# Cross-attention by pairs of heads with turned scores, sums over the keys split between GpSimd and VectorE

**Trace summary.** The page is one execution under the profiler, slowest core; times in us unless marked ns, Lnnn a source line. Parts: engine busy times, 40 slices in busy tenths (PEclk is TensorE's granted clock), DMA queues, the critical chain, the costliest instruction groups (busy, mean ns, idle before and its releaser), DMA issues. The chain is left out here.

```text
span 2299.0 us, 35269 instructions
## 1 busy us (share of the span) xinstructions
PE 2183.8 (95%) x12710; PEld 1893.9 (82%) x12710; DVE 1207.0 (53%) x2404; ACT 1039.0 (45%) x2188; POOL 162.8 (7%) x136
## 2 busy tenths in 40 slices
PE   7999999999999996999999999999999999998789
PEld 6778888888888885899989989898898999876567
DVE  6832222222222221777767766676676777645654
ACT  5521111111111111566666666566666666732543
POOL 2500000000000000000000000000000000000100
PEclk9999999999999998999999999999999999999899
DMA  7834343434444344332240322214032230384242
GB/s 242 289 128 137 92 137 99 131 107 123 115 115 123 106 128 129 132 92 93 65 130 15 123 69 92 94 42 137 27 110 81 79 106 10 115 302 162 76 68 92
DMA packets 232946, 259.38 MB, mean 113 GB/s; under 512 B 26256, under 2 KB 180112, under 8 KB 232752
## 3 DMA queue, kind: packets, MB, share of 16 engines
q1 hardware_dynamic: 232752, 256.85, 35.8%
HBM read 167.69 MB, written 89.13 MB: 112 GB/s over the span
## 5 line engine op out<-in xcount | busy, mean ns | idle before, releaser
L1025 DVE TENSOR_TENSOR probsT_part<-psum,probsT_part 128x512 fp32r<-128x512 f32 x544 | 375.5, 690 | 326.3 <-ACT probsT_part L967 326.1
L877 PE MATMUL psum<-keysT_parts,queries 128*128 128x512 f32 (+1 forms) x1728 | 487.0, 407 | 21.9 <-PEq L303 21.9
L902 PE MATMUL psum<-probsT_part,values_parts 128*128 128x256 f32 x3264 | 494.3, 287 | 10.6 <-DVE probsT_part L1025 10.6
L902 PEld LDWEIGHTS psum<-probsT_part,values_parts 128*128 128x128 f32 x3264 | 455.1, 190 | 57.1 <-DVE probsT_part L1025 19.7
L967 ACT ACTIVATE probsT_part<-psum 128x512 fp32r<-128x512 f32 x544 | 324.3, 596 | 357.1 <-PE psum L889 357.1
L959 ACT ACTIVATE scores<-scores,minus_max 128x512 f32<-128x512 f32 (+1 forms) x576 | 398.5, 692 | 35.1 <-DVE minus_max L1019 35.1
L445 PE MATMUL psum<-wv_part,key_rowsT_part 128*128 128x512 f32 x1632 | 378.6, 391 | 2.7 <-DVE kT_out_parts L612 2.7
L445 PE MATMUL psum<-wk_part,key_rowsT_part 128*128 128x512 f32 x1632 | 379.1, 391 | 0.0
L1012 DVE TENSOR_SCALAR_CACHE_REDUCE scores<-psum 128x512 f32<-128x512 f32 (+1 forms) x576 | 364.3, 652 | 24.2 <-PE psum L877 24.1
L445 PEld LDWEIGHTS psum<-wv_part,key_rowsT_part 128*128 128x128 f32 x1632 | 308.3, 189 | 67.6 <-DVE kT_out_parts L612 3.2
L445 PEld LDWEIGHTS psum<-wk_part,key_rowsT_part 128*128 128x128 f32 x1632 | 303.8, 188 | 61.6
(11 more groups left out here) (153 smaller groups left out, 1503.8 us busy)
## 6 DMA issues: line engine op xcount, KB each, us to landing
v_scratch<-v_out_parts SPq DMA_DIRECT2D x68, 512.0 KB, 4.6
k_scratch<-kT_out_parts SPq DMA_DIRECT2D x68, 512.0 KB, 6.4
keysT_parts<-k_scratch SPq DMA_DIRECT2D x64, 512.0 KB, 4.5
values_parts<-v_scratch SPq DMA_DIRECT2D x32, 1024.0 KB, 5.5
v_out_parts<-in_WqB SPq DMA_DIRECT2D x32, 512.0 KB, 5.1
key_rows<-in_ctxT SPq DMA_DIRECT2D x32, 512.0 KB, 6.8
wo_raw<-in_Wo SPq DMA_DIRECT2D x16, 1024.0 KB, 7.0
q_scratch<-kT_out_parts SPq DMA_DIRECT2D x16, 512.0 KB, 6.9
```

The costliest lines, as they stand in the source:

```text
L877: mm = eng.matmul(ps[:, S_BANK + n % 3, 0:width], queries[:, m, s, (n % 2) * P:(n % 2 + 1) * P], keysT[k][:, at:at + width], start=(i == 0 ...
L902: mm = eng.matmul(ps[:, O_BANK + m % 2, 0:ROWS], values[s][:, 2 * p + k, :], probsT[v][:, (m + p) % 2, k, :], start=(p == 0 and k == 0 and ...
L1025: eng.tensor_tensor(probsT[1][:, (m + p) % 2, :, :], ps[:, T_BANK + (m + p) % 2, :].rearrange("p (k r) -> p k r", r=ROWS), probsT[0][:, (m ...
```

**Old kernel.**

| what | us |
|---|---|
| time, median of 3 runs (2295.28 to 2300.95) | 2297.29 |
| the profiled execution's own time | 2300.74 |
| its span in the profile | 2299.0 |
| TensorE busy | 2183.8 (95%) |
| VectorE busy | 1207.0 (53%) |
| ScalarE busy | 1039.0 (45%) |
| GpSimd busy | 162.8 (7%) |

**Reference program.**

```python
kv = jnp.concatenate([context, latents], axis=1)          # 4352 x 1024
q = rms_norm((latents @ Wq) by heads, q_norm_w)           # 32 heads, 256 x 128
k = rms_norm((kv @ Wk) by heads, k_norm_w)                # 8 heads, 4352 x 128
v = (kv @ Wv) by heads                                    # 8 heads, 4352 x 128
scores = jnp.einsum('bhgqd,bhkd->bhgqk', qg, k) * scale
probs = jax.nn.softmax(scores.astype(jnp.float32), axis=-1)
out = jnp.einsum('bhgqk,bhkd->bhgqd', probs, v)
return out @ Wo
```

**Change tried.** The cross-attention is written anew, by 16 pairs of heads that share a key head, with all steps written out in place of a loop over the key heads. The scores are computed turned (keys on partitions, the 512 queries of a pair as columns), so the transposes are gone. The row maxima come from a pass of their own, one step's unit at a time for the next pair: 17 units a pair of high-part products only, which VectorE reduces out of PSUM (1,024 columns each). GpSimd multiplies the negated maxima into a diagonal matrix, a matmul with ones spreads them, and in each step two matmuls over 32 rows each add them to the two banks of scores before the six matmuls of scores. ScalarE applies the exponential twice a step to 1,024 columns: into SBUF rounded (the high part), and in place in PSUM. VectorE subtracts to get the low part, and adds the second key tile of each step from PSUM into an accumulator; GpSimd adds the first key tile into its own accumulator from the high and the low part, two additions of 512 columns a step. The fold and split of the sums and the scaling and splitting of the outputs are on GpSimd, the reciprocals in 8 pieces on VectorE. The weighing with values is 6 matmuls of 512 columns a step, two steps behind the scores. The output projection starts behind the last step, and its last weights are split there. The key and query loads are per key head and per pair.

```diff
+    PAIRS = HEADS // 2
     STEPS = KEY_TILES // 2
+    TOTAL = PAIRS * STEPS
+    UNITS = 17
+    WIDE = 2 * ROWS
+    PIECES = 8
+    PIECE = WIDE // PIECES
+    EVACUATE_AT, SUMS_AT, INVERT_AT = 2, 5, 6
+    POOL_AT = {1: "fold", 2: "sum_high", 3: "sum_low", 13: "diagonal", 14: "norm", 15: "high", 16: "low"}
+    SPREAD_AT = 15
+    def units_at(G):
+        if G < 4:
+            return [n for n in (UNITS + 2 * G, UNITS + 2 * G + 1) if n < TOTAL]
+        return [G + 21] if G + 21 < TOTAL else []
...
+    def s_bank(G):
+        return 2 * (G % 2)
+    def o_bank(g):
+        return 4 + g % 2
+    def unit_bank(n):
+        return 6 if n >= UNITS else (6, 0, 2, 4)[n % 4]
+    def norm_output(eng, g):
+        eng.wait_ge(s_rc, PIECES * (g + 1))
+        eng.tensor_tensor(o_rows[:, :], o_rows[:, :], inverse[:, :], ALU.mult).then_inc(s_out, 1)
+    def high_output(eng, g):
+        eng.wait_ge(s_out, 3 * g + 1)
+        wait(eng, s_ost, 32 * g)
+        eng.tensor_tensor(by_tile(o_part[:, 0, :]), by_tile(o_rows[:, :]), ones_wide, ALU.mult).then_inc(s_out, 1)
+    def low_output(eng, g):
+        eng.wait_ge(s_out, 3 * g + 2)
+        eng.tensor_tensor(o_part[:, 1, :], o_rows[:, :], o_part[:, 0, :].bitcast(F32), ALU.subtract).then_inc(s_out, 1)
...
         @block.gpsimd
+            def accumulate(G):
+                g, s = G // STEPS, G % STEPS
+                mine = acc[:, g % 2, 0:WIDE]
+                high, low = probs_hi[:, G % 3, 0:WIDE].bitcast(F32), probs_lo[:, G % 3, 0:WIDE].bitcast(F32)
+                if s == 0:
+                    eng.wait_ge(s_acc, G + 1)
+                    eng.tensor_tensor(mine, high, low, ALU.add).then_inc(s_pacc, 2)
                 else:
+                    eng.wait_ge(s_ph, G + 1)
+                    eng.wait_ge(s_pacc, 2 * G)
+                    eng.tensor_tensor(mine, mine, high, ALU.add).then_inc(s_pacc, 1)
+                    eng.wait_ge(s_acc, G + 1)
+                    eng.wait_ge(s_pacc, 2 * G + 1)
+                    eng.tensor_tensor(mine, mine, low, ALU.add).then_inc(s_pacc, 1)
+            def fold(g):
+                eng.wait_ge(s_acc, STEPS * (g + 1))
+                eng.wait_ge(s_pacc, 2 * STEPS * (g + 1))
+                eng.tensor_tensor(acc[:, g % 2, 0:WIDE], acc[:, g % 2, 0:WIDE], acc[:, g % 2, WIDE:2 * WIDE],
+                                  ALU.add).then_inc(s_sum, 1)
+            def sum_high(g):
+                eng.wait_ge(s_sum, 3 * g + 1)
+                wait(eng, s_sm, g)
+                eng.tensor_tensor(by_tile(sums[:, 0, :]), by_tile(acc[:, g % 2, 0:WIDE]), ones_wide,
+                                  ALU.mult).then_inc(s_sum, 1)
+            def sum_low(g):
+                eng.wait_ge(s_sum, 3 * g + 2)
+                eng.tensor_tensor(sums[:, 1, :], acc[:, g % 2, 0:WIDE], sums[:, 0, :].bitcast(F32),
+                                  ALU.subtract).then_inc(s_sum, 1)
+            def diagonal(g):
+                eng.wait_ge(s_fm, g + 1)
+                wait(eng, s_bc, g)
+                eng.tensor_tensor(diag[:, :, :], core.ident[:, :].unsqueeze(1).broadcast_to([P, 4, P]),
+                                  over_last(minus_max[:, g % 2, :], (P, 4, P)), ALU.mult).then_inc(s_diag, 1)
+            diagonal(0)
+            for G in range(TOTAL):
+                g, s = G // STEPS, G % STEPS
+                accumulate(G)
+                what = POOL_AT.get(s)
+                if what == "diagonal":
+                    if g + 1 < PAIRS:
+                        diagonal(g + 1)
+                elif what and g > 0:
+                    work[what](eng, g - 1) if what in ("norm", "high", "low") else work[what](g - 1)
...
         @block.tensor
+            def unit(n):
+                g, u = n // UNITS, n % UNITS
+                j = g // 2
+                if u == 0:
+                    eng.wait_ge(s_q[g % 3], 16 * (g // 3 + 1))
+                if g % 2 == 0 and u in (0, 12):
+                    eng.wait_ge(s_hi[j % 2][u // 12], 16 * (j // 2 + 1))
+                wait(eng, s_mx, n if n >= UNITS else n - 3)
+                bank = unit_bank(n)
+                if u < UNITS - 1:
+                    cp, qt = u // 4, u % 4
+                    for half in range(2):
+                        at = (2 * cp + half) * BANK
+                        mm = eng.matmul(ps[:, bank + half, :], queries[:, g % 3, 0, qt * P:(qt + 1) * P],
+                                        keys_hi[j % 2][:, at:at + BANK], start=True, stop=True)
+                else:
+                    for qt in range(4):
+                        mm = eng.matmul(ps[:, bank + qt // 2, (qt % 2) * ROWS:(qt % 2 + 1) * ROWS],
+                                        queries[:, g % 3, 0, qt * P:(qt + 1) * P],
+                                        keys_hi[j % 2][:, CTX:KEYS], start=True, stop=True)
+                mm.then_inc(s_unit, 1)
+            def spread(g):
+                eng.wait_ge(s_diag, g + 1)
+                wait(eng, s_rc, PIECES * (g - 1))
+                eng.matmul(ps[:, o_bank(g), :], ones_r[:, :], diag[:, :, :].rearrange("p t n -> p (t n)"),
+                           start=True, stop=True).then_inc(s_bc, 1)
+            def scores(G):
+                g, s = G // STEPS, G % STEPS
+                j = g // 2
+                if s == 0:
+                    eng.wait_ge(s_shift, g + 1)
+                if g % 2 == 0 and s in (0, 6, 12):
+                    eng.wait_ge(s_lo[s // 6], 16 * (j + 1))
+                wait(eng, s_acc, G - 1)
+                for i in range(2):
+                    eng.matmul(ps[:, s_bank(G) + i, :], share_r[32 * i:32 * (i + 1), :],
+                               shift[32 * i:32 * (i + 1), g % 2, :], start=True, stop=False)
+                for i in range(2):
+                    at = slice((2 * s + i) * P, (2 * s + i + 1) * P)
+                    for keys, part in ((keys_hi[j % 2], 0), (keys_hi[j % 2], 1), (keys_lo, 0)):
+                        mm = eng.matmul(ps[:, s_bank(G) + i, :], keys[:, at], queries[:, g % 3, part, :],
+                                        start=False, stop=(keys is keys_lo))
+                mm.then_inc(s_s, 1)
+            def weigh(G):
+                g, s = G // STEPS, G % STEPS
+                j = g // 2
+                if g % 2 == 0 and s in (0, 6, 12):
+                    eng.wait_ge(s_val[s // 6], 16 * (j + 1))
+                eng.wait_ge(s_acc, G + 1)
+                for i in range(2):
+                    for n, (v, part) in enumerate(PASSES):
+                        probs = (probs_hi[:, G % 3, :], probs_lo[:, G % 3, :])[part]
+                        mm = eng.matmul(ps[:, o_bank(g), :], value_parts[:, v, 2 * s + i, :],
+                                        probs[:, i * WIDE:(i + 1) * WIDE],
+                                        start=(s == 0 and i == 0 and n == 0),
+                                        stop=(s == STEPS - 1 and i == 1 and n == 2))
+                mm.then_inc(s_pv, 1)
+            def spread_sums(g):
+                eng.wait_ge(s_ev, g + 1)
+                eng.wait_ge(s_sum, 3 * g + 3)
                 for n in range(2):
...
             for n in range(UNITS):
+                unit(n)
+            spread(0)
+            for G in range(TOTAL):
+                g, s = G // STEPS, G % STEPS
+                scores(G)
+                for n in units_at(G):
+                    unit(n)
+                if s == SPREAD_AT and g + 1 < PAIRS:
+                    spread(g + 1)
+                if s == SUMS_AT and g > 0:
+                    spread_sums(g - 1)
+                if G > 1:
+                    weigh(G - 2)
+            weigh(TOTAL - 2)
+            weigh(TOTAL - 1)
+            eng.wait_ge(s_acc, TOTAL)
+            project(0, 0)
+            project(0, 1)
+            spread_sums(PAIRS - 1)
+            project(1, 0)
+            project(1, 1)
 
         @block.scalar
+            def exponentials(G):
+                g = G // STEPS
+                rows = ps[:, s_bank(G):s_bank(G) + 2, :]
+                eng.wait_ge(s_s, G + 1)
+                wait(eng, s_pv, G - 2)
+                wait(eng, s_pacc, 2 * (G - 2))
+                eng.activation(probs_hi[:, G % 3, :].rearrange("p (i n) -> p i n", n=WIDE), rows, ACT.Exp).then_inc(s_ph, 1)
+                eng.wait_ge(s_ph, G + 1)
+                eng.activation(rows, rows, ACT.Exp).then_inc(s_p, 1)
+            def evacuate(g):
+                eng.wait_ge(s_pv, STEPS * (g + 1))
+                wait(eng, s_out, 3 * g)
+                eng.activation(o_rows[:, :], ps[:, o_bank(g), :], ACT.Copy).then_inc(s_ev, 1)
+            def copy_shift(g):
+                eng.wait_ge(s_bc, g + 1)
+                eng.activation(shift[:, g % 2, :], ps[:, o_bank(g), :], ACT.Copy).then_inc(s_shift, 1)
...
         @block.vector
+            def maximum(n):
+                g, u = n // UNITS, n % UNITS
+                bank = unit_bank(n)
+                eng.wait_ge(s_unit, n + 1)
+                if u == 0:
```

(190 more changed lines are left out.)

336 lines of the change are left out of this document (64 added, 272 removed).

**Predicted.** TensorE was taken to bound the cross-attention. 16 pairs at 63 us save 65 us, and 8 for the first maxima plus 5 for the projection are given back: 2,297 - 65 + 13 = 2,245; predicted 2,240 us, range 2,165 to 2,350.

**Outcome.** The kernel now needs 0.59% more time.

| what | before, us | after, us |
|---|---|---|
| time, median | 2297.18 | 2310.22 |
| span in the profile | 2299.0 | 2307.8 |
| TensorE busy | 2183.8 | 2201.1 |
| VectorE busy | 1207.0 | 1343.2 |
| ScalarE busy | 1039.0 | 896.9 |

The change made the kernel slower by 0.6%: the ratio of the times, taken in turns on one chip, is 1.0059 with a 95% interval of 1.0042 to 1.0076.

A forecast was written before the change was run, and what follows sets the result against it.

The forecast's parts named there:

- its 67.1 us before: Cross-attention before the change: a pair of heads costs 67.1 us, and 16 pairs about 1,073 us.
- the products which add the maxima cost at most one width each: Scores on TensorE: within 275 widths at 232 ns, 63.8 us a pair; 17 fewer if 32-row products overlap, 59.9 us.
- the weighing at 256 columns costs 151 ns a product and gains from 512: Weighing with values: 256 columns at 151 ns each before, replaced by 102 widths of 512 a pair at 232 ns.
- the engines' interplay adds to a pair, so that it takes 63 us: Steady pairs: three engines within 15%, with two score buffers, won't interleave perfectly, so a pair is put at 63 us.
- VectorE's load of 57 us: VectorE per pair: 17 maxima, 17 subtractions, 17 additions and the reciprocals, 54 to 57 us before any gap.
- the reciprocals' part, taken as 1 to 4 us: VectorE's reciprocals in each pair, assumed to take 1 to 4 us.
- The strongest way to a slower kernel: GpSimd's additions slow to 1.75 us beside VectorE: pair 71 us, kernel 2,374 us; chance of slower by over 0.3%: 0.22.
- the first maxima cost 8 us: Before the first scores: maxima with nothing beside them, VectorE at 1.22 us each, give back some 8 us.
- the projection moved behind the last step costs 5 us: Output projection: its work moved behind the last step gives back 5 us.
- the prediction's sum of 2,245: Whole kernel: 2,297 - 65 + 13 = 2,245 us.
- the forecast of 2,240 us: Whole kernel: predicted 2,240 us, range 2,165 to 2,350 us; chance 0.72 of faster by over 0.3%.

**Why the prediction was wrong.**

**The main cause.** TensorE sets the time, and the rewriting gives it as much work as it takes away. Counted in TensorE's starts, an undisturbed pair of heads cost 64.9 us before: 13.4 for the transposes, 25.8 for the scores, 25.1 for the weighing in products of 256 columns, and 0.5 for spreading. After, it costs 65.8 us. The scores take 23.1, the weighing in products of 512 columns 23.1, the two 32-row products of each step that add the negated maxima 11.1 with what surrounds them, the maxima pass 7.7, and the spreading 0.7. So the transposes and the cheaper scores and weighing gave 18.1 us, and the adding of the maxima and the maxima pass took 18.8 back. That the adding is paid by TensorE is shown: with these two products left out, and nothing else, the kernel took 2193.75 us, 116 less. With all but one unit of the maxima pass left out it took 2193.56 us, 117 less; this run also took VectorE's reductions away, so it shows what the pass costs as a whole.

**What hid this.** The kernel before averaged 67.1 us a pair, since TensorE stood for 3.2 to 5.0 us in five pairs and worked at half the full clock (1.2 GHz, granted clock 0.50) behind each stop. These five cost 34 us together. They lie where the loop over the key heads jumps back, and with the loop written out they are gone; no run puts the loop back to show that it was the cause. If it was, writing the loop out gained 34 us, which the prediction did not name though its 67.1 us before hold them, and the rewriting with the loop kept would have lost some 47 us in place of 13 (an estimate from these two numbers).

**The step that failed: that the products which add the maxima cost at most one width each.** A width is one matmul of 512 columns. The prediction counted 275 widths a pair at 0.232 us, 63.8 us, or 59.9 if the two 32-row products of a step overlap. The count was right and the price nearly (0.227), and the overlap came true. But between products of 128 rows the two bring two changes of the number of rows. These cost 0.41 us a step, 17 x 0.41 = 7 us a pair, a term that the sum did not have; the overlap gives only 0.21 us a step back. With the same additions over all 128 rows the pair took 62.4 us, which is 275 x 0.227, and the kernel 2260.54 us, 50 less than the change and 1.6% faster than before. With both products on the same 32 rows, so that they can't overlap, it took 2367.91 us. This one term has more weight than the whole measured loss of 13 us.

The Trainium skill, "TensorE: Matmul & The Clock Gate", section "What overlaps and what doesn't", says that a weight load overlaps with products in flight only where their row groups differ. This trace differs from that, and the measurement decides: loads of 128 rows are hidden under products of 128 rows throughout (16 products in 3.63 us), though they use the same rows. The unhidden ones are those at the change from 128 rows to 32 and from 32 to 128. The same page, section "Packing small matmuls — row/col tiling", has products of 32 rows on distinct row groups run concurrently; the trace agrees (two in 0.50 us).

**That the weighing at 256 columns costs 151 ns a product and gains from 512.** The price was read from busy time divided by count, which here holds the tail of each group of six. By the starts it is 0.123 us. The 204 products of a pair took 25.1 us, and the 102 of 512 columns take 23.1. The turn to 512 columns is worth 2 us a pair, where the prices used made it 7.

**That the engines' interplay adds to a pair, so that it takes 63 us.** The step was wrong in kind, and its number came near by luck. TensorE was busy 978 of 980 us. With half of GpSimd's additions left out the pairs still took 65.8 us. With the maxima added over all 128 rows the pair took just its 275 widths, 62.4 us, with nothing for interplay. VectorE's load of 57 us (1.22 + 1.22 + 0.68 a step, and 8 reciprocals of 0.55) lay where it had been put, though the reciprocals' part, taken as 1 to 4 us, is 4.4. The other engines set a floor of 57.6 us a pair, seen only once TensorE's work is cut below it. The strongest way to a slower kernel was sought in GpSimd's additions at 1.75 us each, a price that no row of the kernel before gave; they took 1.29.

**That the first maxima cost 8 us.** The first units' part took 23.4 us in place of 15.9, as forecast, but began at 912.4 us in place of 919.0, so that 0.9 us was the sum. Fewer loads are issued ahead of it; that this is the reason was not tested.

**That the projection moved behind the last step costs 5 us.** It costs 26.1. Eleven are the 48 products that used to run inside the last head. 8.6 us are a wait: the loads of its first outputs stand in the queue behind the store of the last pair but one, whose outputs GpSimd finishes late. Behind this wait the granted clock is 0.53 on average, near the lower level of 1.2 GHz (third number from the end):

```profile
1998.00:2009.00 11.00, 5.48 (x14) 4.34 (x15) 0.00 (x0) 0.36 (x1) 3.41 (x3) 0.53 0.95 331
```

With these loads issued ahead of that store (and the 128-row products) the kernel took 2250.05 us, 10.5 less than with the 128-row products alone, and the first 24 products of the projection took 5.6 us in place of 8.4. Of the rest, 4 us are one more wait (4.15 us, at the line that opens the kernel's block), whose cause was not followed. Products at the lower clock add about 4 us, and the other waits are 2 us shorter than before.

**Taken together.** The pairs saved 18.6 us in place of 65, which is 46 us short; the tail is 21 us over and the start 7 us the other way. That is 60 of the 65 us between the prediction's sum of 2,245 and the measured 2,310. Most of the rest is that the profiled executions lie 8.8 us apart and the medians 13. With both faults mended the rewriting is 1.9% faster than the kernel before. That this is close to the forecast of 2,240 us is in part luck, since the forecast held an allowance for interplay that was not needed, nothing for the 32-row products' cost, and too little for the tail.

**What to carry to other kernels.**

Where TensorE sets the time, count a rewriting in TensorE's starts, and put every helper product that it brings (maxima of their own, additions by a product with ones) against what it removes; work given to idle engines gains nothing by itself. A small product between full ones is not cheap for having few rows: here two of 32 rows between products of 128 cost 0.20 us more than two of 128 rows, so try it filled up to its neighbours' rows. Take a price from starts, and look whether an average over a long stretch hides two kinds of steps, as the five stops here. Where loads and stores share a queue, look at the end for a load whose data have long been there and which stands behind a store of what is finished last.

**What the runs showed of the hardware.**

Two products of 32 rows on different rows of the array start together and last 0.50 us (fp32r, 512 columns), but going from 128 rows to 32 and back costs 0.41 us: the weights of the first product after each change are not loaded under the product before it. On the same 32 rows both in a row last 0.73 us together. The load of the second of these two is hidden under the first. Products of 128 rows, each with weights of its own, keep a pace of 0.227 us for 512 columns; those of 256 columns, in groups of six or four, keep 0.118 us within a group. A reciprocal of 64 columns on VectorE takes 0.545 us, as against 0.17 for 2 columns. GpSimd's additions of two SBUF operands of 512 columns take 1.29 us beside a VectorE that is over 80% busy, and GpSimd's operations of this size take 1.28 where VectorE is idle. After TensorE had stood for 4.5 us the granted clock was 0.50 (1.2 GHz) in the 4.5 us that followed, and after 8.6 us it was 0.53 over 11 us.
